# When the expert results of the last layer are read back: one wait for all tiles, or one for the first 40 and one for the rest

### What does this kernel compute?

```
x = x + cross_attention(layernorm(x), ctx, mask)
u = layernorm(x)
logits = u @ Wg;  topi = top_k(logits, 2);  gates = softmax over the two
for e in range(16):
    y = y + ((silu(u @ W1[e] + b1[e]) * (u @ W11[e] + b11[e])) @ W2[e] + b2[e]) * gates[:, e]
z = silu(u @ Ws1 + bs1) * (u @ Ws11 + bs11) @ Ws2 + bs2
out = x + y + z
```

### What was edited?

The loads and adds of the results are cut into five pieces: batches 0, 1 and 2 as before, and batch 3 in two halves of two tiles. `SETTLED` = 16 + 2 x (2048 - 512) / 128 = 40. SP waits for the scatters of tiles 0 to 39 (ten on each of the four semaphores) and issues the loads of pieces 0 to 2; then it waits for all scatters as before and issues the loads of pieces 3 and 4; then it stores the five pieces in order. VectorE makes a pair of adds for each piece. There is one more load, one more store, two more adds and one more semaphore. All other engines' programs are the same; the power of the layer norm stands on POOL (L855) in both kernels.

```diff
+SETTLED = NE + 2 * (TOK - S) // P
+PIECES = tuple((QT * c, QT) for c in range(B - 1)) + ((NT - QT, QT // 2), (NT - QT // 2, QT // 2))
...
-        ld_r = [sem(f"ld_r{c}") for c in range(B)]
+        ld_r = [sem(f"ld_r{i}") for i in range(len(PIECES))]
...
+            pairs = result_dram[SLOTS:SLOTS + 2 * TOK, :].rearrange("(p t k) d -> p t k d", t=NT, k=2)
+
+            def load_results(i):
+
+                t, count = PIECES[i]
+                sp.dma_start(xo[:, t:t + count, :, :], pairs[:, t:t + count, :, :]).then_inc(ld_r[i], 16)
+
+            for r in range(4):
+                sp.wait_ge(returned[r], (SETTLED - r + 3) // 4 * 16)
+            for i in range(B - 1):
+                load_results(i)
             for r in range(4):
                 sp.wait_ge(returned[r], (RUN - r + 3) // 4 * 16)
-            pairs = result_dram[SLOTS:SLOTS + 2 * TOK, :].rearrange("(p t k) d -> p t k d", t=NT, k=2)
-            for c in range(B):
-                sp.dma_start(xo[:, QT * c:QT * c + QT, :, :], pairs[:, QT * c:QT * c + QT, :, :]).then_inc(ld_r[c], 16)
-            for c in range(B):
-                sp.wait_ge(out_done, c + 1)
-                sp.dma_start(out[:, QT * c:QT * c + QT, :], xs[:, QT * c:QT * c + QT, :]).then_inc(stored, 16)
+            for i in range(B - 1, len(PIECES)):
+                load_results(i)
+            for i, (t, count) in enumerate(PIECES):
+                sp.wait_ge(out_done, i + 1)
+                sp.dma_start(out[:, t:t + count, :], xs[:, t:t + count, :]).then_inc(stored, 16)
             sp.wait_ge(zeroed, 16)
-            sp.wait_ge(stored, 16 * B)
+            sp.wait_ge(stored, 16 * len(PIECES))
...
-            for c in range(B):
-                dve.wait_ge(ld_r[c], 16)
-                rows = xs[:, QT * c:QT * c + QT, :]
-                link(dve.tensor_tensor(rows, rows, xo[:, QT * c:QT * c + QT, 0, :], ALU.add))
-                dve.tensor_tensor(rows, rows, xo[:, QT * c:QT * c + QT, 1, :], ALU.add).then_inc(out_done, 1)
+            for i, (t, count) in enumerate(PIECES):
+                dve.wait_ge(ld_r[i], 16)
+                rows = xs[:, t:t + count, :]
+                link(dve.tensor_tensor(rows, rows, xo[:, t:t + count, 0, :], ALU.add))
+                dve.tensor_tensor(rows, rows, xo[:, t:t + count, 1, :], ALU.add).then_inc(out_done, 1)
```

### What does the profiler show before the change?

The page is one execution under the profiler, slowest core; times in us unless marked ns, Lnnn a source line. Parts: engine busy times, 40 slices in busy tenths (PEclk is TensorE's granted clock), DMA queues, the critical chain, the costliest instruction groups (busy, mean ns, idle before and its releaser), DMA issues.

```text
span 315.7 us, 6054 instructions
## 1 busy us (share of the span) xinstructions
PE 274.9 (87%) x1836; PEld 207.8 (66%) x1836; DVE 215.1 (68%) x713; ACT 149.6 (47%) x313; POOL 139.0 (44%) x227
## 2 busy tenths in 40 slices
PE   7678899988989999998998889999699999999800
PEld 7655455745656556564564467899589999999800
DVE  2856666774786779766797458883257787787806
ACT  3323687644656456564654654422145545545300
POOL 4555433421531234845338402745016576675720
PEclk9797999997999999999999999999999999999975
DMA  6999920000000098000001100118615959685147
GB/s 216 372 369 396 406 102 4 0 0 2 0 1 2 0 354 317 27 27 17 2 0 35 37 1 2 51 34 239 215 41 159 313 163 275 225 267 189 52 139 284
DMA packets 24080, 42.12 MB, mean 133 GB/s; under 512 B 2689, under 2 KB 11777, under 8 KB 24049
## 3 DMA queue, kind: packets, MB, share of 16 engines
q1 hardware_dynamic: 21520, 36.52, 34.4%
q0 software_dynamic: 2528, 5.22, 4.8%
HBM read 27.00 MB, written 14.73 MB: 132 GB/s over the span
## 4 chain that ended last, share of the span: by engine, by line
PE 62%; DVE 20%; DMA 6%; issue 5%; POOL 4%; ACT 2%; POOLq 0%; DVEq 0%; ACTq 0%; SPq 0%
DVE mpad L572 7%; PE ps L1432 6%; PE ps L1438 6%; PE ps L1449 6%; PE ps L1208 5%; PE ps L1166 4%; PE ps L1194 4%; PE ps L1204 4%; PE ps L1167 4%; PE ps L1179 3%; POOL slot_rows L868 3%; PE ps L1192 3%; PE ps L1222 2%; PE ps L1116 2%; PE ps L1117 2%
## 5 line engine op out<-in xcount | busy, mean ns | idle before, releaser
L572 DVE TENSOR_REDUCE mpad<-ps 128x2 f32<-128x308 f32 x128 | 55.3, 472 | 34.1 <-PE ps L1167 33.7
L818 POOL TENSOR_SCALAR ks<-k_stack,cst 128x160 fp32r<-128x160 f32 x64 | 31.2, 501 | 83.0 <-DVE k_stack L557 83.0
L930 POOL DMA_INDIRECT result_rows<-yo,dest x47 | 44.9, 956 | 38.3 <-DVE yo L792 35.3
L995 ACT ACTIVATE pf<-ps 128x512 f32<-128x512 f32 x80 | 46.5, 596 | 16.9 <-PE ps L1208 10.8
L1167 PE MATMUL ps<-ks,qs 96*128 96x308 f32 x128 | 46.0, 416 | 0.0
L1166 PE MATMUL ps<-mq_b,identb 128*128 128x308 bf16 x128 | 38.8, 309 | 6.6 <-DVE mpad L572 6.0
L868 POOL DMA_INDIRECT slot_rows<-xr,slot x32 | 31.5, 985 | 14.4 <-issue 14.0
L1194 PE MATMUL ps<-qs,ks 128*128 128x512 f32 x64 | 37.6, 589 | 0.0
L1166 PEld LDWEIGHTS ps<-mq_b,identb 128*128 128x128 bf16 x128 | 12.5, 98 | 34.4 <-issue 28.9
L1103 ACT ACTIVATE e_s<-ps,wu 128x128 f32<-128x128 f32 x62 | 19.4, 363 | 22.0 <-PE ps L1432 22.0
L1449 PE MATMUL ps<-wd,e_h 128*128 (+1 forms) x188 | 28.7, 277 | 0.6 <-DVE yo L792 0.6
(11 more groups left out here) (190 smaller groups left out, 612.9 us busy)
## 6 DMA issues: line engine op xcount, KB each, us to landing
wu<-w_biased SPq DMA_DIRECT2D x31, 322.0 KB, 4.7
wr<-w_up SPq DMA_DIRECT2D x1, 5152.0 KB, 24.9
w_biased<-wr SPq DMA_DIRECT2D x1, 5152.0 KB, 16.7
slot_rows<-zero SPq DMA_DIRECT2D x1, 3120.0 KB, 27.4
xg<-slot_rows SPq DMA_DIRECT2D x12, 260.0 KB, 3.6
wd<-w_down SPq DMA_DIRECT2D x1, 2048.0 KB, 11.8
xo<-result_rows SPq DMA_DIRECT2D x4, 512.0 KB, 5.4
out<-xs SPq DMA_DIRECT2D x4, 256.0 KB, 2.3
```

Of the source, the lines that this page charges most:

```text
L572: dve.tensor_reduce(mpad[:, m % 2, q, 96 + 2 * a:98 + 2 * a], ps[:, KS_ + a, 0:2 * SK].rearrange("p (c k) -> p c k", c=2), AX.X, ALU.max, ...
L930: pool.indirect_dma_start(out=result_dram[:, :], out_offset=bass.IndirectOffsetOnAxis(ap=dest[:, n:n + 1], axis=0), in_=yo[:, n % 4, :], i ...
L995: act.activation(pf[:, n % RP, :], ps[:, ST_ + n % 2, :], ACT.Exp, scale=DK ** -0.5).then_inc(exp_done, 1)
```

### How fast was the old version?

| what | value |
|---|---|
| median of three runs | 316.48 us (315.83 to 317.02) |
| the profiled execution | 317.54 us, of which the span in the trace is 315.7 us |
| PE, DVE, ACT, POOL busy | 274.9 us (87%), 215.1 us (68%), 149.6 us (47%), 139.0 us (44%) |
| `xo` loads | 4 of 512 KB, 5.4 us to landing in the median |
| `out` stores | 4 of 256 KB, 2.3 us to landing in the median |

### What was predicted before the run?

The prediction saw a serial tail of 11.99 us behind 303.71, with SP, VectorE and DMA engines idle ahead of it. Shortening it by 4.38 less 0.2 for scatters gave 4.2 us, so 312.3 us, range 311.2 to 314.2.

### Faster or slower?

New time over old: 0.9888, so faster.

The changed kernel takes 313.08 us in the median of 7 runs (310.9 to 314.77), the one before, run beside it, 316.7 us (314.17 to 317.93): a ratio of 0.9888 with a 95% interval of 0.9839 to 0.9938, that is 2.0 to 5.1 us less. A second comparison, with 12 and 24 runs (313.25 against 315.34 us), gave 0.9936 (0.9900 to 0.9972), 0.9 to 3.2 us less. Both kernels spread over several us from run to run, so the size is known only as some 2 to 3 us, where the two intervals overlap. The forecast was 4.2 less, at 312.3.

What follows compares the result with a forecast made beforehand.

Steps and rivals of the forecast that it cites:

- When the early loads can go: SP: tile 39's scatter starts at 292.49 and lands at 294.7, so pieces 0 to 2 are issued from 294.9.
- The cover for the early adds: VectorE: adds of pieces 0 to 2 end before piece 3 arrives, costing nothing while about 3 us of cover holds.
- The new tail of 7.61 us: Behind 303.71: piece 3's landing 3.65, adds 1.66, last store 2.25 us; 7.61 against 11.99, 4.38 us less.
- The scatters behind the early loads: DMA engines, tiles 41 to 44: loads delay scatters that VectorE's results wait for; cost 0 to 1.35 us, 0.2 taken.
- Two signs: Wrong if results 45 and 46 waited over 1 us each, or a scatter took clearly over 0.96 us beside an add.
- The adds beside POOL: Adds of pieces 0 and 1 during POOL's scatters 45 and 46: cost taken as 0, upper end 0.7 us.
- Rival B: Early adds hold POOL's scatter of tile 45, delaying tile 46's by 4.2 us: 316.5 us, no change; chance 0.05.
- A: Dear ends: piece 3 lands in 4.6 us, scatters cost 1.35; gain 2.1, time 314.4 us; chance 0.12.
- C: DMA backlog: early loads and scatters not through before 303.7; 318.5 us, slower by 2.0; chance 0.03.
- D: SP's new wait passes no earlier than the old, so only batch 3's halves matter: 316 us; chance 0.02.
- Sum: Whole kernel: 4.38 - 0.2 = 4.2 us gained, median from 316.48 to 312.3 us; chance 0.78.

Runs made afterwards that it cites:

- yo8: The changed kernel with 8 buffers of `yo` and 8 semaphores in place of 4: 310.19 and 310.66 us, ratios to the kernel before 0.9858 and 0.9806.
- before_yo8: The kernel before the change with 8 buffers of `yo` in place of 4: ratio 0.9995 to the kernel before.

### Why was the prediction right or wrong, point by point?

**When the early loads can go.** Right. Tile 39 was eighth from the end and SP issued the first early load at 290.75, 4.1 us ahead of my 294.9, as the whole stage was by 3.9 us.

**The cover for the early adds.** Right: all six adds ended by 303.6, 2.83 us before those of piece 3 began, although the stall had put them off and the loads took 2 us longer than forecast.

**The new tail of 7.61 us.** Measured from the issue of piece 3 (303.17) to the end (310.4): 7.2 us. Piece 3 landed in 3.23 us (3.65 taken, lower end 3.3), the adds took 1.68 (1.66), and the last store, issued at 308.13, ended the span 2.3 us later (2.25). Against 11.99 that is 4.8 us less, where 4.38 was forecast.

**The scatters behind the early loads.** This is the term of the sum that was mis-sized: "So the cost is 0 to 1.35 us; I take 0.2". It was 2.8 us in one profile and 1.6 in the other. Two signs that the prediction gave for being wrong came up: the result of tile 45 waited for its scatter by more than 1 us (3.62 and 2.30; that of tile 46 by less), and a scatter's issue took clearly over 0.96 us beside an add (1.15). I had the place (result 45 and 46, scatters 41 and 42) and the slack (4.1 us), but took the landing time from stretches with weight loads, 4.35 and 5.5 us, and argued that a short burst would do less. It did more, 7.24 and 5.79: the weight loads come one by one as buffers come free, while here three loads were issued within 1.3 us, 1.5 MB at once. A better estimate was at hand in the prediction's own numbers: its second load, with which the scatter turned out to land, is there at 300.2 or half a us later, and scatter 41 may land at 295.02 + 4.13 = 299.15, which gives 1.1 to 1.6 us of stall. The rest of the 2.8 is that the loads were slower than forecast. That yo8 has no stall, and that the same eight buffers bring nothing in before_yo8, shows that the stall is real and only of the early loads' making.

**The adds beside POOL.** "I take 0": it was 0.19 and 0.12, and 0.48 elsewhere, within the end of 0.7. The row I trusted showed a VectorE instruction that began after POOL's issue had, which costs nothing. What costs is an issue that begins during an add. The rule of the Trainium skill (SBUF — State Buffer, section Who interferes with whom, the part on which operations grab the shared port pair) was the better guide: a VectorE instruction with two SBUF inputs keeps out a GpSimd instruction that reads SBUF until it ends. The nine profiles agree, with 0.06 to 0.48 us by the rest of the add; the tenth issue, 0.02 us into an add, was not kept out. That the hold comes from the adds is shown, since it is gone without them; that it is this port is the page's account, and no run here tests it. Rival B's full price of 4.2 us fell: only one add counts.

**Rivals.** A had the right place and the right sign, at 1.35 us where 2.8 and 1.6 were measured, and mixed it with a dear landing of piece 3 that did not come. C's backlog was real, but over by 299.6, ahead of the last scatter at 300.62, since the stall itself had put that off. D fell: the early loads were issued 12.4 us ahead of the late ones.

**Sum.** By steps: 4.8 won from piece 3 on, 2.8 lost in the stall, 0.2 in the last landing, which took 2.42: 1.8 net. By the tail itself it is 1.4 in this pair, as tiles there came 1.34 us apart and not 1.26. In the second profile it is 2.9. The median moved by 3.6 us in the first comparison and 2.1 in the second, so the forecast of 4.2 lies in the interval of the first (2.0 to 5.1) and outside that of the second (0.9 to 3.2). The medians, 313.08 and 313.25, lay inside the range. That the first came within 0.8 us of the forecast is in part luck: 0.4 us more was won at the end than forecast and 1.4 to 2.6 us more lost in the stall, and by its tail the first pair gained only 1.4 us.

### What carries over to other kernels?

When a transfer is moved forward into a busy stage, ask which small transfers will be issued right behind it, when they can land at the earliest (here with the second of three loads), and who waits for them. Here four more buffers of 512 bytes per partition turned a gain of 2.0 us into one of 4.5 in the same comparison (ratios 0.9936 and 0.9858). Spacing or delaying the burst only moved its cost to another transfer here, and most dearly to the last one. And compare profiles of two kernels from a point ahead of which they are the same: here 3.9 of 5.3 us between the spans had nothing to do with the change.

### What did the runs show of the hardware that was not expected?

- A scatter of 64 KB issued by POOL just behind SP's loads landed in 4.1 to 4.3 us behind one load of 512 KB (5.7 us where that load itself was slow), and in 5.8 to 7.4 us among three issued together, against 2.23 us alone. Among three it landed within 0.5 us of the second, 1.3 to 1.6 us ahead of the third. In the changed kernel no packet of POOL's queue started from 292 to 295.5 us, while 252 packets of the loads did, and only then were the two mixed. Why they don't take turns from the start stays open.
- The issue of an indirect DMA on POOL, 0.96 us, is held when it begins 0.09 to 0.51 us into a VectorE add with both inputs in SBUF: it is longer by the rest of the add less 0.12 us (nine profiles). It was not held 0.02 us into an add (one profile), nor by adds that start 0.18 us or more after it.
- The granted clock of the first 60 us differed between single executions (0.91 to 0.97 in 14 profiles), and the start of scatter 41 with it (290.5 to 295.2 us). That the one causes the other is not shown.
